# A graph layer on one core: TensorE's loop turned by one stage, its register loads inside layer 2, the prologue in another order

## The chip, the core and the metric

One core of a Trainium2 chip runs the whole kernel. TensorE does the matrix products and transposes (a weight load, then a matmul), ScalarE the activations and copies with rounding, VectorE elementwise work and statistics, GpSimd a few small steps, and SyncE's queue issues all DMAs. [...] The metric is the device time of one execution in microseconds; lower is better.

## The reference, cut to what matters

```python
h = jnp.maximum(_layernorm(x), 0.0)                     # x: 12500 x 128, float32
agg = jax.ops.segment_sum(edge_attr_48, dst, 12500)     # 200000 edges x 48, dst sorted
c = jnp.concatenate([h, agg], axis=1)
a = silu(c @ W1 + b1)                                   # 176 -> 256
a = silu(a @ W2 + b2)                                   # 256 -> 256
out = x + (h + (a @ W3 + b3))                           # 256 -> 128
```

## The kernel before, in words

**Tiles.** The nodes are cut into NT = 28 tiles of 448 (the last has 404), and the sorted edges into 391 groups of 512, fourteen to a tile. A group's edges belong to nodes near each other: at most a window of 42 nodes. Everything is float32; products by W1 and W2 are made of a high and a low part (`_hi`, `_lo`) that are rounded separately, so each needs three or two matmuls.

**Stages of a tile on TensorE.** `sum_tile` multiplies the edges of each group by a one-hot matrix (VectorE's `make_onehot`) into `stage`, 56 matmuls. ScalarE copies the sums (`stage_sums`). `place_batch` adds each group's 42 columns into the tile's PSUM bank at a column read from a register; VectorE's `carry_over` adds what hangs over from the tile before. `transposes` turns the normalised rows (`normalize` on ScalarE, after `load_stats`, `aggregate_stats`, `rstd_of`, `shift_of_norm`). `layer1`, `layer2` and `layer3` are the three products. `layer1` and `layer2` each work in two halves, m = 0 and 1, of 128 output columns, and write the same two PSUM banks `z`; so half m of `layer1` waits (`s_h2`, L982) until ScalarE has read half m of the `layer2` before it. `layer2` waits for `s_h1`, `s_h1_hi`, `s_h1_lo`.

**The loops.** Every engine runs `pipeline`: steps 1 to 3 unrolled, steps 4 to 21 in a hardware loop of two steps a turn (nine turns), steps 22 to 29 unrolled. In a step TensorE works on four tiles: `layer1(i-1)`, `sum_tile(i+1)`, `layer3(i-2)`, `transposes(i)`, `place_batch(i+1)`, `layer2(i-1)`. [...]

**Offsets.** `offset_row` in SBUF holds sixteen slots for each tile: the columns at which its groups are placed. `offsets_of(b)` (L908) loads tile b's fourteen (eleven for tile 0) into TensorE's registers with one TENSOR_LOAD. VectorE writes the row in two parts: the first (L664 to 666, signalled by `s_off0`) covers tiles 0 to 8.

**Prologue.** VectorE works out from the first edge of each group where the group goes (`placed`), and `rel_rows`, each edge's node against its group's middle. TensorE turns these (`turn_rows`), ScalarE copies them (`rel_of`, L431), then the one-hots can be made. `clear_carry(k)` (L426) zeroes parts of `agg_carry`, which `carry_over` needs whole. `where_invalid` (L268) has four engines load `any_invalid` after `s_off` and branch to a general path, which these inputs never take. SyncE loads x of tile t when `add_x(t-2)` has signalled `s_plain`.

**What the change touches**, beside TensorE's `step` (L1019) and prologue (L1035 to 1057): ScalarE's prologue (L448 to 453) and its end (L525, 526), its `step` (L506); VectorE's prologue (L691 to 699) and `step` (L827).

The order of TensorE's prologue:

```python
sum_tile(0, 0)
pe.wait_ge(s_off0, 1)
for c in range(1, ROWS): turn_rows(c)
pe.wait_ge(s_small, 1); pe.wait_ge(s_rel, ROWS)
...                                   # placed and invalid turned (L1043 to 1048)
sum_tile(1, 1)
transposes(0, 0)
first_offsets = offsets_of(0)
offsets = offsets_of(1)
where_invalid(pe, mybir.EngineType.PE, general_path)
place_batch(0, 0, first_offsets)
place_batch(1, 1, offsets)
pipeline(pe, step)
```

Of the kernel before, what the change touches and what calls it, by code (L numbers as in the profile page):

```python
# [33 lines left out]
def gnn_kernel(nc, x, dst, edge_attr, W1, b1, W2, b2, W3, b3, out):  # L34
# [16 lines left out]
    NT = -(-N // TILE)  # L51
# [5 lines left out]
    EARLY = 3  # L57
# [8 lines left out]
    SLOT = 16  # L66
# [17 lines left out]
    with ExitStack() as ctx:  # L84
# [192 lines left out]
        def has(i, lag, count):  # L277

            return not isinstance(i, int) or 0 <= i - lag < count
# [137 lines left out]
        def _(act):  # L417
# [30 lines left out]
            clear_carry(0)  # L448
            rel_of(0)
            stage_sums(0, 0)  # L450
            clear_carry(1)
            for c in range(1, ROWS):
# [53 lines left out]
            def step(i, parity):  # L506
                if has(i, 1, NT):
                    relu(i - 1)
                if isinstance(i, int) and i == 1:
                    clear_carry(2)  # L510
                if has(i, 1, NT):
                    split_agg(i - 1)
                if has(i, 1, NT - 2):
                    act.wait_ge(s_carried, i)
                    clear_bank(1 - parity)
                if has(i, 2, NT):
                    activate2(i - 2)
                if has(i, 1, NT):
                    activate1(i - 1)
                if has(i, 0, NT):  # L520
                    normalize(i, parity)
                if has(i, -1, NT):
                    stage_sums(i + 1, 1 - parity)

            stage_sums(1, 1)  # L525
            normalize(0, 0)
            pipeline(act, step)

        @block.vector
        def _(dve):  # L530
# [125 lines left out]
            def offsets_into(b, first, last, many=1):  # L656
                g0 = b * GPT - EARLY + first
                into = offset_row[:, b * SLOT:(b + many) * SLOT].rearrange("p (b k) -> p b k", k=SLOT)[:, :, first:last]
                return dve.tensor_copy(into, place_row[:, g0:g0 + many * (last - first)].rearrange(
                    "p (b k) -> p b k", b=many))  # L660
# [31 lines left out]
            weights_lo()  # L692
            dve.wait_ge(s_rel, ROWS)
            load_stats(1, 1)
            dve.wait_ge(s_stats, 2)
            aggregate_stats(1, 1)
            for half in range(2):
                make_onehot(2, 0, half)
            shift_of_norm(1, 1)

            def general_path():
# [30 lines left out]
                turn(0, gen_rel, g["ok1"], ALU.add)  # L732
                dve.wait_ge(s_onehot, 6)

# [92 lines left out]
            def step(i, parity):  # L827
                if has(i, 1, NT):
                    add_x(i - 1, 1 - parity)
                    carry_over(i - 1, 1 - parity)  # L830
                    relu_lo(i - 1)
                    agg_lo(i - 1)
                if has(i, -2, NT):
                    make_onehot(i + 2, parity, 0)
# [20 lines left out]
        def _(pe):  # L855
# [52 lines left out]
            def offsets_of(b):  # L908
                first, last = batch_of(b)
                _, offsets = nc.values_load_multi_w_load_instructions(  # L910
                    offset_row[0:1, bass.ds(b * SLOT + (first + EARLY), last - first)], engines=[mybir.EngineType.PE],
                    min_val=0, max_val=2 * BANK - WINDOW,
                    skip_runtime_bounds_check_because="valid groups lie within SLACK of their tile")
                return offsets
# [76 lines left out]

            def layer2(t):

                n = PER * nodes_p(t)
                pe.wait_ge(s_h1, M * t + M)
                for m in range(M):
                    cols = slice(m * P, (m + 1) * P)
                    for k in range(M):
# [3 lines left out]
                    for k in range(M):  # L1002
                        pe.wait_ge(s_h1_lo, M * t + k + 1)
                        mm = pe.matmul(z[:, m, 0:n], w2_hi[:, k, cols], h1_lo[:, k, 0:n],  # L1004
                                       start=False, stop=(k == M - 1))
                    mm.then_inc(s_z2, 1)

            def layer3(t):
# [10 lines left out]
            def step(i, parity):  # L1019

                if has(i, 1, NT):
                    layer1(i - 1)
                if has(i, -1, NT):
                    offsets = offsets_of(i + 1)
                    sum_tile(i + 1, 1 - parity)
                if has(i, 2, NT):
                    layer3(i - 2)
                if has(i, 0, NT):
                    transposes(i, parity)
                if has(i, -1, NT):  # L1030
                    place_batch(i + 1, 1 - parity, offsets)
                if has(i, 1, NT):
                    layer2(i - 1)

            pe.wait_ge(s_stage_clear, 1)  # L1035
            sum_tile(0, 0)
            pe.wait_ge(s_off0, 1)
            for c in range(1, ROWS):
                turn_rows(c)
            pe.wait_ge(s_small, 1)  # L1040
            pe.wait_ge(s_rel, ROWS)
# [3 lines left out]
            for c in range(FULL_ROWS):  # L1045
# [3 lines left out]
                      start=True, stop=True, skip_group_check=True).then_inc(s_smallT, 1)  # L1049
            sum_tile(1, 1)  # L1050
            transposes(0, 0)
            first_offsets = offsets_of(0)
            offsets = offsets_of(1)
            where_invalid(pe, mybir.EngineType.PE, general_path)
            place_batch(0, 0, first_offsets)
# [24 lines left out]
```

## Time and profile before

| what | value |
|---|---|
| median of 3 runs | 358.68 us (357.7 to 360.31) |
| the profiled execution | 358.91 us; span 357.1 us |
| TensorE matmuls / weight loads busy | 326.2 us (91%) / 296.9 us (83%) |
| VectorE / ScalarE / GpSimd busy | 266.5 (75%) / 214.4 (60%) / 42.4 us (12%) |
| DMA | 53.07 MB, mean 149 GB/s |
| mean granted TensorE clock | 0.981 of full |
| chain of waits, by line | sum_tile L937 21%, layer3 L1015 15%, place_batch L954 11% |

The span is the time from the first to the last instruction that the profiler saw; the execution's own time is 1.8 us longer. A busy share is of the span. Matmuls overlap in the array and their ends are modelled, so the start of the next weight load tells more of a gap than the end of a matmul does. An engine name with a q behind it (PEldq) is that engine's sequencer. A release (`<-`) names what ended an idle time; "issue" means that no semaphore of another engine did.

### The profile page before, as it was taken

To read this page: it belongs to the slowest core of one execution; us is meant where nothing else is said; L and a number is where in the kernel's file an instruction comes from. 1 tells how busy PE (TensorE), PEld (TensorE's weight loads), DVE (VectorE), ACT (ScalarE), POOL (GpSimd) and SP (SyncE) were. 2 spreads that over 40 slices of the span, in tenths; PEclk is the share of its full clock that TensorE was granted. 3 is DMA by queue.
4 is the path that set the end of the run, shared out by engine and by line. 5 is a ranking of instruction groups with operands and counts; after the bars stand their busy time and mean duration, and the time that the engine had idled before them with its cause. 6 is when DMAs were issued, how large, how long until landed. Compare 5 with 4: busy or idle time off the path is not lost.

```text
span 357.1 us, 13469 instructions
## 1 busy us (share of the span) xinstructions
PE 326.2 (91%) x5150; PEld 296.9 (83%) x5151; DVE 266.5 (75%) x638; ACT 214.4 (60%) x406; POOL 42.4 (12%) x44
## 2 busy tenths in 40 slices
PE   6654999999999999999999999999999999999985
PEld 5643888988898888988898889888898889888984
DVE  7881968978877797778777787879777877776462
ACT  8452675557656675567555765667555755567471
POOL 3041101111001110111001110111011101111000
PEclk9986799999999999999999999999999999999999
DMA  6984057733675356634674357534763456512111
GB/s 196 303 219 149 21 163 209 207 117 106 195 206 154 99 157 206 191 108 119 199 206 135 100 176 206 175 103 133 205 206 110 125 181 207 163 33 52 28 28 49
DMA packets 79194, 53.07 MB, mean 149 GB/s; under 512 B 2912, under 2 KB 78778, under 8 KB 79168
## 3 DMA queue, kind: packets, MB, share of 16 engines
q1 hardware_dynamic: 79168, 52.70, 51.2%
q8 instruction: 19, 0.31, 0.4%
q14 instruction: 7, 0.06, 0.1%
HBM read 46.29 MB, written 6.40 MB: 148 GB/s over the span
## 4 chain that ended last, share of the span: by engine, by line
PE 87%; issue 5%; ACT 4%; DVE 3%; POOL 0%; ACTq 0%; POOLq 0%; DVEq 0%
PE stage L937 21%; PE z L1015 15%; PE agg_ps L954 11%; PE z L1000 8%; PE z L1004 6%; PE z L1001 6%; PE z L983 3%; PE z L988 3%; PE z L984 3%; PE z L989 3%; PE z L985 3%; PE tp L967 3%; ACT xn L471 1%; ACT agg_carry L428 1%; DVE g_tilet L545 1%
## 5 line engine op out<-in xcount | busy, mean ns | idle before, releaser
L937 PEld LDWEIGHTS stage<-onehot,raw 128*48 128x48 f32 x3128 | 73.9, 126 | 19.7 <-issue 19.5
L937 PE MATMUL stage<-onehot,raw 128*48 128x42 f32 x3128 | 77.0, 215 | 10.0 <-issue 9.1
L633 DVE TENSOR_TENSOR onehot<-window,rel 128x1176 f32<-128x1176 f32 (+1 forms) x56 | 76.9, 1376 | 1.9 <-ACT rel L434 1.2
L403 POOL TENSOR_TENSOR rstd<-vareps,minus_half 112x4 f32<-112x4 f32 (+1 forms) x28 | 39.2, 1401 | 287.1 <-DVE vareps L617 287.1
L1015 PE MATMUL z<-w,h 128*112 128x128 f32 (+1 forms) x448 | 56.3, 278 | 1.4 <-ACT h L492 0.8
L1015 PEld LDWEIGHTS z<-w,h 128*112 128x112 f32 (+1 forms) x448 | 50.6, 176 | 3.4 <-issue 2.1
L824 DVE TENSOR_TENSOR out_t<-z,resid 112x512 f32<-112x512 f32 (+1 forms) x28 | 19.3, 691 | 41.5 <-PE z L1015 41.5
L492 ACT ACTIVATE h<-z,b2c 128x448 f32<-128x448 f32 (+1 forms) x56 | 35.4, 632 | 21.5 <-PE z L1004 20.3
L954 PE MATMUL agg_ps<-staged,ident 112*48 112x42 f32 x782 | 42.5, 219 | 4.8 <-issue 4.8
L954 PEld LDWEIGHTS agg_ps<-staged,ident 112*48 112x48 f32 x782 | 39.2, 129 | 8.7 <-issue 5.0
L479 ACT ACTIVATE hT_hi<-tp 128x448 fp32r<-128x448 f32 (+1 forms) x28 | 15.2, 542 | 51.6 <-PE tp L967 51.6
L471 ACT ACTIVATE xn<-x_t,nmr,rstd 112x128 f32<-112x128 f32 (+1 forms) x112 | 45.8, 479 | 0.0
L1000 PE MATMUL z<-h_hi,w_hi 128*128 128x448 f32 (+1 forms) x112 | 43.8, 391 | 0.0
L500 ACT ACTIVATE h<-z,b1c 128x448 f32<-128x448 f32 (+1 forms) x56 | 35.0, 625 | 12.8 <-PE z L989 12.8
L1001 PE MATMUL z<-h_hi,w_lo 128*128 128x448 f32 (+1 forms) x112 | 40.9, 365 | 0.0
L607 DVE BATCH_NORM_STATS2 stats<-x_t 112x6 f32<-112x128 f32 (+1 forms) x112 | 24.4, 280 | 20.8 <-DMA x_t<-in_x_dram 20.7
L798 DVE TENSOR_TENSOR h_lo<-h,h_hi 128x448 fp32r<-128x448 f32 (+1 forms) x56 | 33.2, 622 | 7.2 <-ACT h_hi L504 6.9
L485 ACT ACTIVATE agg_hilo<-agg 48x448 fp32r<-48x448 f32 (+1 forms) x28 | 16.2, 578 | 34.7 <-DVE agg L774 34.6
L504 ACT ACTIVATE h_hi<-h 128x448 fp32r<-128x448 f32 (+1 forms) x56 | 32.3, 576 | 1.8
L1004 PE MATMUL z<-h_lo,w_hi 128*128 128x448 f32 (+1 forms) x112 | 31.9, 366 | 0.0
L1000 PEld LDWEIGHTS z<-h_hi,w_hi 128*128 128x128 f32 x112 | 21.0, 187 | 2.6
L1004 PEld LDWEIGHTS z<-h_lo,w_hi 128*128 128x128 f32 x112 | 21.0, 188 | 1.8
(107 smaller groups left out, 404.7 us busy)
## 6 DMA issues: line engine op xcount, KB each, us to landing
raw<-in_edge_attr_dram SPq DMA_DIRECT2D x55, 672.0 KB, 5.5
x_t<-in_x_dram SPq DMA_DIRECT2D x27, 224.0 KB, 3.5
out_dram<-out_t SPq DMA_DIRECT2D x27, 224.0 KB, 3.6
dst_rows<-in_dst_dram SPq DMA_DIRECT2D x1, 512.0 KB
raw<-in_edge_attr_dram SPq DMA_DIRECT2D x1, 480.0 KB, 4.9
dst_rows<-in_dst_dram SPq DMA_DIRECT2D x1, 256.0 KB, 2.7
out_t<-in_L_gnn_W_dram SPq DMA_DIRECT2D x1, 256.0 KB, 8.1
x_t<-in_x_dram SPq DMA_DIRECT2D x1, 192.0 KB
```

What stands on the lines that cost most here:

```text
L403: pool.tensor_tensor(rstd[0:np_, parity], vareps[0:np_, :], minus_half[0:np_, :], ALU.pow).then_inc(s_rstd, 1)
L471: ln = act.activation(xn[0:np_, parity, q, :], x_t[0:np_, parity, q, :], ACT.Identity, bias=nmr[0:np_, parity, q:q + 1], scale=rstd[0:np_, ...
L492: act.activation(h2[:, m, 0:n], z[:, m, 0:n], ACT.Silu, bias=b2c[:, m:m + 1]).then_inc(s_h2, 1)
L500: act.activation(h1[:, m, 0:n], z[:, m, 0:n], ACT.Silu, bias=b1c[:, m:m + 1]).then_inc(s_h1, 1)
L633: return dve.tensor_tensor(onehot[:, slot, 0:n * PER, :], window[:, :].unsqueeze(1).broadcast_to([P, n * PER, WINDOW]), cols.unsqueeze(2). ...
L798: dve.tensor_tensor(h1_lo[:, m, 0:n], h1[:, m, 0:n], h1_hi[:, m, 0:n].bitcast(F32), ALU.subtract).then_inc(s_h1_lo, 1)
L937: mm = pe.matmul(stage[at:at + ED, pair * WINDOW:(pair + 1) * WINDOW], raw[0:rows, 2 * parity + half, k, j, :], onehot[0:rows, 2 * parity ...
L954: mm = pe.matmul(banks[0:ED, bass.ds(offset, WINDOW)], ident[0:ROW2 + ED, at:at + ED], staged[:, parity if k >= 0 else 1 - parity, group / ...
L1000: pe.matmul(z[:, m, 0:n], w2_hi[:, k, cols], h1_hi[:, k, 0:n], start=(k == 0), stop=False)
L1001: pe.matmul(z[:, m, 0:n], w2_lo[:, k, cols], h1_hi[:, k, 0:n], start=False, stop=False)
L1004: mm = pe.matmul(z[:, m, 0:n], w2_hi[:, k, cols], h1_lo[:, k, 0:n], start=False, stop=(k == M - 1))
L1015: mm = pe.matmul(z3[0:np_, q, :], h2[:, k, q * np_:(q + 1) * np_], w3[:, k, :], start=(k == 0), stop=(k == M - 1))
```

## The change

TensorE's step begins with what was the end of the step before: `layer2(i-2)`, with `offsets_of(i+1)` between its halves, then `layer1(i-1)`, `sum_tile(i+1)`, `layer3(i-2)`, `transposes(i)`, `place_batch(i+1)`. Step 1 has no layer2 and loads its offsets first. In the prologue both first loads of offsets stand behind `turn_rows`, and the branch stands ahead of `transposes(0)`. `offset_row` holds tile 0's values from slot 0 on, so that every tile is loaded from the start of its slots.

ScalarE: `clear_carry(1)` ahead of `stage_sums(0)`; `clear_carry(2)` and `normalize(0)` ahead of `stage_sums(1)`; `normalize` of the last tile at the end of step 26 in place of step 27. VectorE: of the one-hot of tile 2, the first half ahead of the statistics of tile 1, the second half, `shift_of_norm(1)` and `add_x(0)` inside step 1, behind `agg_lo(0)`.

```diff
@@ scalar, prologue
             rel_of(0)
+            clear_carry(1)
             stage_sums(0, 0)
-            clear_carry(1)
@@ scalar, step
-                if isinstance(i, int) and i == 1:
-                    clear_carry(2)
...
-                if has(i, 0, NT):
+                if has(i, 0, NT) and not (isinstance(i, int) and i == NT - 1):
                     normalize(i, parity)
                 if has(i, -1, NT):
                     stage_sums(i + 1, 1 - parity)
+                if isinstance(i, int) and i == NT - 2:
+                    normalize(i + 1, 1 - parity)
+
+            clear_carry(2)
+            normalize(0, 0)
             stage_sums(1, 1)
-            normalize(0, 0)
@@ vector, prologue
             def offsets_into(b, first, last, many=1):
                 g0 = b * GPT - EARLY + first
+                if b == 0:
+                    first, last = first - EARLY, last - EARLY
...
             dve.wait_ge(s_rel, ROWS)
+            make_onehot(2, 0, 0)
             load_stats(1, 1)
             dve.wait_ge(s_stats, 2)
             aggregate_stats(1, 1)
-            for half in range(2):
-                make_onehot(2, 0, half)
-            shift_of_norm(1, 1)
@@ vector, step
                 if has(i, 1, NT):
-                    add_x(i - 1, 1 - parity)
+                    first = isinstance(i, int) and i == 1
+                    if not first:
+                        add_x(i - 1, 1 - parity)
                     carry_over(i - 1, 1 - parity)
                     relu_lo(i - 1)
                     agg_lo(i - 1)
+                    if first:
+                        make_onehot(2, 0, 1)
+                        shift_of_norm(1, 1)
+                        add_x(0, 0)
@@ tensor, offsets_of
-                    offset_row[0:1, bass.ds(b * SLOT + (first + EARLY), last - first)], engines=[mybir.EngineType.PE],
+                    offset_row[0:1, bass.ds(b * SLOT, last - first)], engines=[mybir.EngineType.PE],
@@ tensor, layer2
-            def layer2(t):
+            def layer2(t, b):
...
+                offsets = None
                 for m in range(M):
+                    if m > 0 and b is not None:
+                        offsets = offsets_of(b)
...
+                return offsets
@@ tensor, step
+                if has(i, 2, NT):
+                    offsets = layer2(i - 2, i + 1 if has(i, -1, NT) else None)
+                elif has(i, -1, NT):
+                    offsets = offsets_of(i + 1)
                 if has(i, 1, NT):
                     layer1(i - 1)
                 if has(i, -1, NT):
-                    offsets = offsets_of(i + 1)
                     sum_tile(i + 1, 1 - parity)
...
-                if has(i, 1, NT):
-                    layer2(i - 1)
@@ tensor, prologue
             sum_tile(0, 0)
-            pe.wait_ge(s_off0, 1)
             for c in range(1, ROWS):
                 turn_rows(c)
+            pe.wait_ge(s_off0, 1)
+            first_offsets = offsets_of(0)
+            offsets = offsets_of(1)
...
             sum_tile(1, 1)
+            where_invalid(pe, mybir.EngineType.PE, general_path)
             transposes(0, 0)
-            first_offsets = offsets_of(0)
-            offsets = offsets_of(1)
-            where_invalid(pe, mybir.EngineType.PE, general_path)
             place_batch(0, 0, first_offsets)
```

The general path's wait for `s_onehot` goes from 6 to 5, as one fewer one-hot precedes it.

## Rows read from the trace of the kernel before

**Rows 1.** The chain that ended last, share of the span by engine.

```profile
PE 87%; issue 5%; ACT 4%; DVE 3%; POOL 0%; ACTq 0%; POOLq 0%; DVEq 0%
```

**Rows 2.** Waits of weight loads (total us, times, longest): 40 to 72, 72 to 270.5, 270.5 to 330.

```profile
PEld stage L937 <- issue: 1.4, 3, 0.6
...
PEld stage L937 <- issue: 14.7, 18, 0.8
...
PEld stage L937 <- issue: 2.5, 5, 0.5
PEld z L1015 <- issue: 1.0, 2, 0.6
```

**Rows 3.** Timeline of a loop step (start, length, engine, line): layer1's end to sum_tile.

```profile
117.45 0.63 ACT L492 ACTIVATE h<-z,b2c 128x448 f32<-128x448 f32 x1 [0.60 <-PE z L1004]
...
118.91 0.19 PEld L989 LDWEIGHTS z<-agg_hilo,w1e_lo 112*128 112x128 f32 x1
...
119.91 2.61 PEld L937 LDWEIGHTS stage<-onehot,raw 128*48 128x48 f32 x112 [0.81 <-issue]
```

**Rows 4.** Source line 910, 72 to 270 us (ns least/median/most, first and last start).

```profile
L910 PEldq TENSOR_LOAD <-offset_row x18: 1332/1337/1345, 72.0 to 268.5; - x18
```

**Rows 5.** Source line 995 and timeline: layer2 in a step without a branch.

```profile
L995 PEldq FUSED_REGOPS  x1: 51/51/51, 125.6 to 125.6; - x1
...
126.26 0.19 PEld L1000 LDWEIGHTS z<-h_hi,w_hi 128*128 128x128 f32 x1
...
127.39 0.19 PEld L1000 LDWEIGHTS z<-h_hi,w_hi 128*128 128x128 f32 x1
```

**Rows 6.** Source lines 995 and 262, timeline: layer2 in a step with a branch.

```profile
L995 PEldq FUSED_REGOPS  x1: 37/37/37, 114.0 to 114.0; - x1
...
L262 PEldq ALU_OP  x1: 32/32/32, 114.3 to 114.3; - x1
...
L262 PEldq COMPARE_BRANCH  x1: 215/215/215, 114.5 to 114.5; - x1
...
115.81 0.19 PEld L1000 LDWEIGHTS z<-h_hi,w_hi 128*128 128x128 f32 x1
```

**Rows 7.** DMA: instruction fetches 72 to 270; x tiles, whole span, us to landing.

```profile
q8 instruction: 3, 0.05, 0.1%
...
x_t<-in_x_dram SPq DMA_DIRECT2D x27, 224.0 KB, 3.5
```

**Rows 8.** Timeline of the prologue (idle time before and its releaser in brackets).

```profile
14.56 4.30 ACT L428 ACTIVATE agg_carry<-zeros 48x4928 f32<-48x4928 f32 x1
...
20.04 1.44 PE L1043 MATMUL z<-ident,g_placed 128*1 128x128 f32 x6 [4.09 <-ACT rel L434]
...
21.00 0.16 DVE L625 SCALAR_TENSOR_TENSOR nmr<-meanvar,rstd 112x4 f32<-112x4 f32 x1 [0.92 <-POOL rstd L403]
...
21.65 3.41 PE L937 MATMUL stage<-onehot,raw 128*48 128x42 f32 x112
...
24.95 2.67 DVE L633 TENSOR_TENSOR onehot<-window,rel 128x1176 f32<-128x1176 f32 x2
...
32.64 4.22 PE L954 MATMUL agg_ps<-staged,ident 112*48 112x42 f32 x50 [4.78 <-issue]
...
50.81 0.39 PE L937 MATMUL stage<-onehot,raw 128*48 128x42 f32 x9 [0.20 <-issue]
```

**Rows 9.** Stretches: busy (count) of PE, PEld, DVE, ACT, POOL; granted clock; DMA.

```profile
20.00:25.00 5.00, 4.96 (x126) 4.34 (x126) 3.42 (x19) 1.44 (x4) 1.43 (x2) 0.67 0.77 218
35.00:40.00 5.00, 4.91 (x32) 4.46 (x31) 4.29 (x10) 1.80 (x4) 0.00 (x0) 0.50 0.00 0
35.60:46.30 10.70, 10.38 (x172) 9.22 (x171) 9.64 (x24) 6.55 (x14) 1.31 (x1) 0.78 0.24 72
```

**Rows 10.** Source line 910, 27 to 32 us, as rows 4.

```profile
L910 PEldq TENSOR_LOAD <-offset_row x2: 1357/2093/2829, 27.3 to 30.2; - x2
```

**Rows 11.** Timeline of the tail: transposes of the last tile.

```profile
341.91 0.30 PE L967 MATMUL tp<-ident,xn 101*128 101x101 f32 x1 [1.24 <-ACT xn L471]
```

More of the change, by code:

```diff
@@ L732, in general_path @@
                 turn(0, gen_rel, g["ok1"], ALU.add)
-                dve.wait_ge(s_onehot, 6)
+                dve.wait_ge(s_onehot, 5)
                 turn(1, rel, g["shift"], ALU.subtract)
```

## The prediction

> **What bounds the kernel now.** I read the chain of waits first: 87% of the span is TensorE and 5% is "issue", with ScalarE and VectorE at 4% and 3% [rows 1]. So the end is set by TensorE's own stream, and only idle time inside that stream can be won. The list of TensorE's idle stretches comes next, taken from weight loads, since the modelled end of a matmul hides part of a gap. Inside the loop there is one cause: all 18 sum_tiles start late, 14.7 us together, 0.82 each [rows 2]. The same wait costs 1.4 us ahead of the loop and 2.5 us behind it. The timeline of one loop step says why. In layer1 the weights of m=1 wait for h2 of the step before, whose ACTIVATE ends at 118.08; its last weight load starts at 118.91; the next one, of sum_tile, would follow at about 119.11 and comes at 119.91 [rows 3]. Between them TensorE's sequencer runs one TENSOR_LOAD; the loop's eighteen take 1.34 us each [rows 4]. The sequencer can hand over matmuls well ahead of the array, but that wait for h2 has just used up its lead: only layer1's second half, five matmuls of 0.20 us, covers a load of 1.34 us plus the register operations around it. True cost 0.80 us a step (0.82 less the usual 0.02 between weight loads).
>
> Ahead of the loop the gaps are larger: 4.09 us before the placed rows are turned, released by rel; 4.78 us between transposes(0) and the first placing matmul [rows 8]. In the latter stand the two loads of offsets (2.83 and 1.36 us [rows 10]) and the branch on any_invalid. [...] In the tail transposes(27) wait 1.24 us for the last normalize [rows 11].
>
> **The loop.** Turning it alters no order among matmuls: layer2(i-1) was last in step i and is now first in step i+1. Two things move: the load of offsets goes between the two halves of layer2, and the loop's own branch goes ahead of layer2 instead of behind it.
>
> What covers the load there? In a step without a branch the register operation at the head of layer2 stands at 125.6 while the array is still placing; its first weight load is at 126.26, and that of m=1 is due at 127.39 [rows 5]. How fast matmuls pass the sequencer shows in the step with a branch: between the operation at layer2's head, 114.0, and the branch at 114.5 all twelve matmuls of layer2 went by [rows 6]. Half of them take at most 0.2 us. So the load starts near 125.6+0.05+0.2+0.15 = 126.0, ends at 127.35, and m=1 comes 0 to 0.15 late; I take 0.1. In a step with the branch, the loop's operations (an ALU_OP at 114.3, the branch from 114.5 for 0.22, one more behind it; 0.45 us) now stand before layer2's head: the load runs from 114.85 to 116.2, while m=1 was due at 115.81 [rows 6]; 0.6 late with its register operations. A pair of steps costs 0.7 in place of 1.6; nine pairs give **-8.1 us**. The waits of layer2 cost the sequencer nothing (h1, h1_hi and h1_lo of a tile are complete a whole sum_tile earlier), and the lead that the load no longer eats before sum_tile is kept by layer1, whose wait for h2 stays. Ends: no lateness at all -14.4; the whole 1.34 us bare in each step (1.34-0.80)x18 = +9.7. I stay near the rows of the sequencer, as they time the very place.
>
> Outside the loop addresses are constants and no branch stands near, so the load hides: sum_tile(4), the one of the three ahead of the loop that the prologue's sum below leaves over, **-0.5**, and five behind it, 2.5 less spacing, **-2.3** [rows 2]. Ends: nothing, and -3.9 with all of rows 2.
>
> **The prologue.** ScalarE's clear_carry(1), 4.30 us at 14.56, is what rel_of(1) to (3) waited for [rows 8]. Ahead of stage_sums(0) it fills time in which ScalarE idled anyway and ends near 14.1. rel is then ready at about 16.3, right behind the turned rows. TensorE now does its two loads here, from 13.7: 2.83+1.36 by the old rows, to 18.1. So L1043 starts at 18.1 in place of 20.04, and sum_tile(1) at 19.7. With 2.1 us of idleness in place of 4.1 I take the clock as staying full: the sum ends at 22.5 in place of 25.1. The branch waits for s_off, which waits for nmr(0) on VectorE's queue (21.16 [rows 8]) and the casts: 21.9, passed by 22.7. normalize(0), now ahead of stage_sums(1) and behind clear_carry(2) (1.4 us, in ScalarE's idle time), runs 21.2 to 22.85. Placing starts at 23.5 in place of 32.64. Then VectorE is late: behind its queue the statistics of tile 1 end at 25.0-0.5, plus one onehot of 1.38 moved ahead (the pair took 2.67 [rows 8]), plus 0.8 for its own branch: carry_over(0) starts at 26.7 in place of 35.6. Layer1(0) follows at 28.1. From there to layer1(1) VectorE is the bound. The old stretch 35.6 to 46.3 has 9.64 us of its work in 10.70 us [rows 9]; onehot(2,0,1), nmr(1) and add_x(0) move into it, 2.2 us, and add_x(0), now at 30.8, is what SyncE's queue waits for before it loads x of tile 2 (landing 3.5 us later [rows 7]); statistics and both h_lo stand behind that landing. I get hT_lo(1) at 41.2, and sum_tile(3) at 43.3 in place of 50.81 [rows 8]: **-7.5**. Ends: -3.5, if the clock drops as before and the first load's 2.83 us push the rest; -9.1, what placing itself gains.
>
> **The tail.** normalize(27) runs after stage_sums(27), about 331.0 to 332.6, just ahead of the next relu; transposes(27) then follow layer3 directly: **-1.3** [rows 11]. Ends 0 and -1.4.
>
> Sum: -8.1-0.5-2.3-7.5-1.3 = -19.7. The profiled execution took 358.91 us (span 357.1), 0.2 above the median 358.68, well inside the three runs. 358.91-19.7 = 339.2; I say **339**.
>
> **Rules against it.** Rows show one load of fourteen registers at 1.34 us, and one of eleven at 2.83 us [rows 4, 10]. [...] Rows also show three instruction blocks fetched in 72 to 270 us, for nine branches of which eight jump back [rows 7]: no fetch at each. [...]
>
> **Rivals.** *A, slower:* in its new place, with the array's queue full, the load takes what the first one took, 2.83 us. Lateness grows by 1.49 in each of 18 steps: 339.2+26.8 = 366. It decides from a load of about 2.4 us. For it: one such row, and none of a load over a full queue. Against: the eighteen of the loop [rows 4]. 4%. *B, the gap only moves:* the load waits for the matmuls queued before it, so layer2's m=1 comes 0.8 late each step: 339.2+8.1 = 347. For: it is exposed where it stands now, and the rows don't show it anywhere else. Against: the branch at 114.5 ran with placing unfinished. 10%. *C, the branch shows:* fetch stalls behind the loop reach 0.6 us, the longest of layer3 there [rows 2]; nine of them: 344.6. 8%. *D, prologue given back:* VectorE or the clock leaves 3.5 of 7.5: 343. For: VectorE has almost no idle time there. 13%. *E, nothing of it acts* (the tile ahead is not waited for where I think): 358.7, 2%. My own case (335 to 342) has 63%.
>
> The range 334.5 to 346 holds my case, C and D: 84 in 100, less what falls outside the spread of each. A measurement tells about 1% from no change (3.6 us): faster 0.94, same 0.02, slower 0.04.
>
> **What would show it.** Weight loads of sum_tile in the loop follow layer1's at once; L1000 of m=1 shows idle time near 0.1 and 0.6 in alternation, period about 10.9 and 11.2 in place of 11.57. Placing starts near 23.5, sum_tile(3) near 43; the clock stays at its higher level between 20 and 40 us. transposes(27) show no wait. Wrong would be: TENSOR_LOAD rows far over 1.34; an idle row of L1000 of 0.8 in each step; VectorE or a DMA releasing TensorE in the loop.

## The result and the profile after

The changed kernel takes **356.99 us** (355.38 to 359.06), the one before beside it on the same chips 359.62 (357.7 to 360.83), twenty runs each: ratio 0.9928, 95% interval 0.9909 to 0.9947. It is 0.7% faster, where the forecast was 339 us and at least 1% faster; the prediction was wrong. The profiled execution took 355.8 us (span 354.0), 3.1 less than before, where the sum had 19.7.

The page of after: its span, and the chain of waits by engine.

```profile
span 354.0 us, 13451 instructions
...
PE 83%; issue 8%; DVE 5%; POOL 2%; ACT 1%; POOLq 0%; DVEq 0%; ACTq 0%
```

Against [rows 1], "issue" has risen from 5 to 8%: TensorE waits more, not less, for its own sequencer. GpSimd, new on the chain, stands mostly for `rstd_of` (L403) of the first three tiles, 6.2 us together.

The waits of weight loads in after's loop, 60 to 268 us (total us, times, longest):

```profile
PEld z L1010 <- issue: 13.8, 18, 1.2
PEld stage L944 <- issue: 5.2, 17, 0.3
```

and its loads of offsets in the same stretch (ns least/median/most):

```profile
L917 PEldq TENSOR_LOAD <-offset_row x18: 1812/1930/2169, 64.2 to 262.9; - x18
```

[Rows 2] had 14.7 us, all of it at sum_tile. Of that 5.2 stayed where it was, 0.31 a step, and 13.8 now stand ahead of layer2's second half (L1010 is the old L1000). A load's row gives its source line (L917 is the old L910), its count, its least, median and longest time, and its first and last start. The load itself has grown from 1.34 [rows 4] to 1.93 us. A pair of steps of after, weight loads:

```profile
104.34 2.60 PEld L944 LDWEIGHTS stage<-onehot,raw 128*48 128x48 f32 x112 [0.31 <-issue]
...
112.89 0.19 PEld L1010 LDWEIGHTS z<-h_hi,w_hi 128*128 128x128 f32 x1 [1.09 <-issue]
...
116.36 2.60 PEld L944 LDWEIGHTS stage<-onehot,raw 128*48 128x48 f32 x112 [0.32 <-issue]
...
124.34 0.19 PEld L1010 LDWEIGHTS z<-h_hi,w_hi 128*128 128x128 f32 x1 [0.53 <-issue]
...
127.83 0.26 PEld L944 LDWEIGHTS stage<-onehot,raw 128*48 128x48 f32 x8 [0.31 <-issue]
```

The lateness alternates as forecast (more in the step with the loop's branch), but is 1.09 and 0.53 in place of 0.6 and 0.1. The pair takes 23.49 us; before it was 23.13 (96.78 to 119.91).

A ledger by the first weight load of sum_tile(3), of sum_tile(22) and of sum_tile(27), and the end of the span, read from the timelines (us):

| kernel | start to sum(3) | sum(3) to sum(22) | to sum(27) | to the end | span |
|---|---|---|---|---|---|
| before | 50.78 | 219.38 | 57.49 | 29.47 | 357.1 |
| after | 46.79 | 221.53 | 56.85 | 28.83 | 354.0 |
| difference | -3.99 | +2.15 | -0.64 | -0.64 | -3.1 |
| forecast | -7.5 | -8.1 | -2.8 (with sum(4)) | -1.3 | -19.7 |

### The profile page after: what moved, and what is told of

The parts are those of the page before. It is cut to its first block, busy times and chain, and to the rows that moved or that the text cites. A ratio compares the mean times of both kernels' runs of the same rounds, so it can differ in the third digit from the quotient of the medians.

```text
span 354.0 us, 13451 instructions
## 1 busy us (share of the span) xinstructions
PE 331.5 (94%) x5150; PEld 296.2 (84%) x5151; DVE 267.5 (76%) x638; ACT 211.7 (60%) x406; POOL 39.8 (11%) x44
## 4 chain that ended last, share of the span: by engine, by line
PE 83%; issue 8%; DVE 5%; POOL 2%; ACT 1%; POOLq 0%; DVEq 0%; ACTq 0%
PE stage L944 19%; PE z L1026 15%; PE agg_ps L961 10%; PE z L1010 9%; PE z L1014 6%; PE z L1011 6%; PE z L990 3%; PE z L995 3%; PE z L992 3%; PE z L996 3%; PE z L991 3%; PE tp L974 3%; POOL rstd L403 2%; DVE onehot L634 1%; DVE farthest L576 1%
## 5 line engine op out<-in xcount | busy, mean ns | idle before, releaser
L944 PE MATMUL stage<-onehot,raw 128*48 128x42 f32 x3128 | 78.0, 216 | 0.2 <-DVE onehot L634 0.2
L403 POOL TENSOR_TENSOR rstd<-vareps,minus_half 112x4 f32<-112x4 f32 (+1 forms) x28 | 36.6, 1307 | 285.9 <-DVE vareps L618 285.9
L492 ACT ACTIVATE h<-z,b2c 128x448 f32<-128x448 f32 (+1 forms) x56 | 35.2, 631 | 32.8 <-PE z L1014 32.3
L1010 PE MATMUL z<-h_hi,w_hi 128*128 128x448 f32 (+1 forms) x112 | 45.9, 410 | 7.8 <-issue 7.2
L799 DVE TENSOR_TENSOR h_lo<-h,h_hi 128x448 fp32r<-128x448 f32 (+1 forms) x56 | 34.3, 624 | 14.3 <-ACT h_hi L504 13.9
L1010 PEld LDWEIGHTS z<-h_hi,w_hi 128*128 128x128 f32 x112 | 20.9, 187 | 18.5 <-issue 16.3
L990 PE MATMUL z<-hT_hi,w1x_hi 128*128 128x448 f32 (+1 forms) x56 | 21.2, 379 | 2.4 <-ACT h L492 2.1
```

Source lines behind the costliest of these rows:

```text
L403: pool.tensor_tensor(rstd[0:np_, parity], vareps[0:np_, :], minus_half[0:np_, :], ALU.pow).then_inc(s_rstd, 1)
L492: act.activation(h2[:, m, 0:n], z[:, m, 0:n], ACT.Silu, bias=b2c[:, m:m + 1]).then_inc(s_h2, 1)
L799: dve.tensor_tensor(h1_lo[:, m, 0:n], h1[:, m, 0:n], h1_hi[:, m, 0:n].bitcast(F32), ALU.subtract).then_inc(s_h1_lo, 1)
L944: mm = pe.matmul(stage[at:at + ED, pair * WINDOW:(pair + 1) * WINDOW], raw[0:rows, 2 * parity + half, k, j, :], onehot[0:rows, 2 * parity ...
L1010: pe.matmul(z[:, m, 0:n], w2_hi[:, k, cols], h1_hi[:, k, 0:n], start=(k == 0), stop=False)
```

## The experiments

Unless a count says otherwise, "loads" are the loop's eighteen loads of offsets, and every ratio is to the kernel before on the same chip.

### The place of the load

**Behind both halves of layer2** (after, otherwise unchanged).

```diff
-                    if m > 0 and b is not None:
-                        offsets = offsets_of(b)
...
-                return offsets
+                return offsets_of(b) if b is not None else None
```

> The load of offsets stands between layer2 and layer1 in place of between layer2's halves. Both theories say that the load was not covered where the change put it, and differ in why it takes 1.8 to 2.2 us there and not 1.34. Traffic (the load shares its way to SBUF with the transfers in flight at that moment): still 1.8 to 2.1 us here, as the same transfers are in flight. Queue (it is slowed by what stands in TensorE's queue): longer, since six more matmuls stand ahead of it. By either it is hidden, because the sequencer would wait there for hT_lo and h2 anyway until about 2.6 us after layer2's last matmul is handed over: no idle row of layer2's m=1, period of the loop near 11.1 us, 341 us in all. If covering it is impossible (the array waits wherever the load stands), 355 to 359.

Measured: **343.61 us** (342.7 to 345.23), ratio 0.9578 (0.953 to 0.9626). Its loads in the loop (60 to 260 us):

```profile
L917 PEldq TENSOR_LOAD <-offset_row x18: 1767/1900/2070, 63.6 to 251.8; - x18
```

The waits of weight loads there, the only row over 0.3 us:

```profile
PEld stage L944 <- issue: 5.5, 18, 0.3
```

And the timeline, two sum_tiles in a row:

```profile
101.64 2.60 PEld L944 LDWEIGHTS stage<-onehot,raw 128*48 128x48 f32 x112 [0.31 <-issue]
...
112.72 2.60 PEld L944 LDWEIGHTS stage<-onehot,raw 128*48 128x48 f32 x112 [0.31 <-issue]
```

The load is as long as in after, but nobody waits for it; every step, with or without the branch, takes 11.08 us. One step shows what covers it: the load runs from 108.13 to 110.16 while all twelve weight loads of layer2, already handed over, run from 108.00 to 110.34, and the h2 that layer1 waits for is written at 110.17. Between the halves only six stand ahead of it. And the 0.31 ahead of sum_tile is still there though no load is near: it isn't the load's. So what the load exposed before was 219.4 less 19 x 11.08 = 8.9 us in nineteen steps, 0.47 each, and not the 0.80 of the forecast. The time expected was 341, some 2.6 us under the median.

**Ahead of sum_tile again**, with all else of after.

```diff
-                    offsets = layer2(i - 2, i + 1 if has(i, -1, NT) else None)
-                elif has(i, -1, NT):
-                    offsets = offsets_of(i + 1)
+                    layer2(i - 2, None)
                 if has(i, 1, NT):
                     layer1(i - 1)
                 if has(i, -1, NT):
+                    offsets = offsets_of(i + 1)
```

> The turned loop and the new prologue and tail stay; the load stands between layer1 and sum_tile again, where it was before the change. Traffic: 1.34 us again, as no transfer is in flight at that moment; sum_tile's weights late by 0.8 us a step; the prologue and tail alone remain, 353 to 355 us. Queue: 1.34 us as well. If the branch ahead of layer2 costs by itself, steps with a branch stay longer than the others and the time is 356 or more.

Measured: 354.95 us (354.66 to 356.73), ratio 0.9896 (0.9851 to 0.9941). The loads of its loop:

```profile
L917 PEldq TENSOR_LOAD <-offset_row x18: 1333/1338/1345, 69.0 to 266.0; - x18
```

The waits there:

```profile
PEld stage L944 <- issue: 15.1, 18, 1.0
```

The loop is the old one (219.9 us from sum(3) to sum(22)). Prologue and tail together are worth 1.0%, some 3.7 us; moving the load between the halves lost what after lacks to this version.

**The turned loop alone**, load between the halves, prologue and tail as before.

> TensorE's loop as after the change, prologue and tail as before it. If the loop lost about 0.18 us a step by the change and the prologue and tail won about 5 us, this is slower than the kernel before: 360 to 363 us. If the loop neither lost nor won, 358 to 359.

Measured: 362.06 us (360.65 to 362.81), ratio 1.0067 (1.0042 to 1.0093). Its loads, the loop's eighteen and the one ahead of them:

```profile
L910 PEldq TENSOR_LOAD <-offset_row x19: 1840/1909/2161, 58.7 to 268.8; - x19
```

The waits of layer2's second half there:

```profile
PEld z L1003 <- issue: 13.3, 18, 1.2
```

So the loop's edit as made is a loss. 2.1 us of it stand in the loop (221.5). sum_tile(3) also starts at 52.8 in place of 50.8, but that isn't the edit's: the kernels below that keep the old loop and prologue have it between 52.0 and 52.7 too. Its cause isn't shown.

### What lengthens the load

In after SyncE issues the store of a finished tile 0.3 to 0.9 us ahead of the load; before it was 4.2 to 4.4 us ahead, by the timelines. Three kernels shrink one kind of transfer each, three change the store's time. SyncE's queue issues the load of x behind the store (in after 0.8 to 1.0 us, at 110.87 behind 109.90), so whatever moves the store moves it too; the kernel with small x tells the two apart.

**Small stores:** after, of 112 partitions only two are written out; the rest of `out` isn't.

```diff
-                for a, b in ([(0, TP)] if np_ == TP else [(0, 96), (96, np_)]):
+                for a, b in ([(0, 2)] if np_ == TP else [(0, 2), (96, 98)]):
```

> The kernel after, but each store writes 2 of its 112 partitions, so most of the output is not written. Traffic by stores alone (reads of SBUF): the loads of offsets fall to 1.34 us and layer2's m=1 comes 0.55 us less late. Traffic of any kind: they stay at 1.6 us or more, since edges and x are still in flight. Queue: no change, 1.8 to 2.1.

Measured (one run): 346.15 us. Its loads:

```profile
L917 PEldq TENSOR_LOAD <-offset_row x19: 1337/1475/1641, 66.2 to 267.0; - x19
```

The waits ahead of layer2's second half:

```profile
PEld z L1010 <- issue: 4.0, 14, 0.4
```

**Small x** (two partitions from tile 2 on) and **small edges** (two partitions from tile 4 on); both compute with what is left in the buffers.

```diff
-                for a, b in ([(0, TP)] if np_ == TP else [(0, 96), (96, np_)]):
+                for a, b in ([(0, TP if isinstance(t, int) and t < 2 else 2)] if np_ == TP else [(0, 2), (96, 98)]):
```

> The kernel after, but from tile 2 on only 2 partitions of x are loaded (the output is wrong for that). If stores alone slow the load of offsets (their reads of SBUF): loads stay at 1.8 to 2.0 us. If x has a share of it: 1.4 to 1.7.

> The kernel after, but from tile 4 on only 2 partitions of the edges are loaded (the sums are wrong for that). Stores and x remain. If stores alone slow the load: it stays at 1.8 us or more. If it takes edges and stores together, since the transfers queue up behind each other and fill the engines: down to 1.34 to 1.5, and the time near 345.

Measured (one run each): 353.75 and 353.84 us. They are some 3 us under after, which wasn't followed up; the loads are as in after. The loads with small x:

```profile
L917 PEldq TENSOR_LOAD <-offset_row x18: 1808/1919/2180, 63.2 to 261.8; - x18
```

The loads with small edges:

```profile
L918 PEldq TENSOR_LOAD <-offset_row x18: 1851/1910/1944, 63.8 to 261.8; - x18
```

Of the three only the store matters. Now its time.

**Before, the store held** until the first half of the next layer2.

```diff
                 sp.wait_ge(s_out, t + 1)
+                if has(t, 0, NT - 1):
+                    sp.wait_ge(s_z2, M * (t + 1) + 1)
```

> The kernel before with one more wait: each store starts only when the first half of the next tile's layer2 is done, some 2.3 us later, so that it is in flight while the offsets are loaded at the kernel before's place. If stores in flight slow the load wherever it stands: 1.34 us becomes 1.6 to 2.0, sum_tile's weights come later by as much, 0.3 to 0.6 us a step, 365 to 370 us. If the new place itself slowed it (placing or layer2 on the array): 1.34 us stays, 359.

Measured (one run): 359.75 us. SyncE's stores in the timeline:

```profile
106.26 0.36 SPq L320 DMA_DIRECT2D out_dram<-out_t  x1
...
117.80 0.36 SPq L320 DMA_DIRECT2D out_dram<-out_t  x1
```

The loads that follow them by 1.9 us:

```profile
L912 PEldq TENSOR_LOAD <-offset_row x2: 1339/1343/1347, 108.1 to 119.7; - x2
```

No effect at 1.9 us, although some 470 packets of the store (512 B each) ran during each load. The two kernels that decide move the store further.

**After, the store held** by the same line, which there puts it behind the load.

> The kernel after, with SyncE's store of a tile held until the first half of the next tile's layer2 is done (a wait on s_z2), so that it is issued behind TensorE's load of offsets and no longer 0.3 to 0.9 us ahead of it. Theory (a store just issued slows the load): the loads of the loop fall from 1.8-2.0 to 1.34 us, the lateness of layer2's second half from 0.53 and 1.08 us to about 0 and 0.45, 1.1 us a pair, 9 pairs: about 347. Rival (the place between the halves of layer2, with the array's queue full, slows it): the loads stay at 1.8 to 2.0 us and the time at 357 or above.

Measured: **346.35 us** (345.84 to 348.61), ratio 0.9644 (0.9618 to 0.967). The loads of its loop:

```profile
L919 PEldq TENSOR_LOAD <-offset_row x18: 1333/1340/1352, 65.6 to 257.3; - x18
```

The waits there (L1012 is layer2's second half, L992 layer1's first):

```profile
PEld stage L946 <- issue: 5.5, 18, 0.3
PEld z L992 <- issue: 3.3, 9, 0.4
PEld z L1012 <- issue: 3.0, 8, 0.4
```

**Before, the store held** one half longer (`+ 2` for `+ 1`), which puts it 0.6 to 0.9 us ahead of the load.

> The kernel before, with the store held until the second half of the next tile's layer2 is done, so that it is issued some 0.3 us ahead of the load of offsets in place of 4.2. Theory (a store just issued slows the load): the loop's eighteen loads rise from 1.34 to about 1.9 us, sum_tile's wait from 0.82 to 1.35, 18 x 0.55 = +10: about 369. Rival (place and queue matter, not the store): loads 1.34 us, 359.

Measured: **373.83 us** (372.41 to 374.55), ratio 1.0408 (1.037 to 1.0446). Its stores in the timeline:

```profile
109.51 0.36 SPq L320 DMA_DIRECT2D out_dram<-out_t  x1
...
121.82 0.36 SPq L320 DMA_DIRECT2D out_dram<-out_t  x1
```

The loads just behind these two, and those of the whole loop:

```profile
L912 PEldq TENSOR_LOAD <-offset_row x2: 1914/1918/1923, 110.4 to 122.5; - x2
...
L912 PEldq TENSOR_LOAD <-offset_row x18: 1840/1904/1923, 61.8 to 268.2; - x18
```

The waits of its loop:

```profile
PEld stage L939 <- issue: 20.6, 18, 1.4
PEld z L985 <- issue: 5.9, 9, 0.8
```

Both expectations of the store held, both of the rival (place, full queue) fell: with the store away, the load between the halves is 1.34; with the store close, the load in its old place is 1.90. In nine of the steps layer1's first half now comes 0.8 late (L985) and sum_tile 0.8 in place of 1.4; why the wait splits so was not followed up. The time is 4.8 us over the expected 369, but the loop grew by 11.1 us (230.4 against 219.4), near the expected 10: the rest lies outside it, 1.2 ahead of sum_tile(3) and 2.2 from sum_tile(22) to sum_tile(27).

The same shows inside single kernels. In the version with the branch moved (further down) one store outside the loop came late, 0.6 us behind the start of its load. That load took 1.34 us between neighbours of 2.05 and 1.91:

```profile
L917 PEldq TENSOR_LOAD <-offset_row x1: 1336/1336/1336, 284.9 to 284.9; - x1
...
285.54 0.35 SPq L318 DMA_DIRECT2D out_dram<-out_t  x1
```

Two more kernels have one such load each, 1.34 us, the store 0.9 and 1.1 us behind its start; with a store only 0.2 us behind it (old prologue, load behind layer2), a load took 1.62.

**Sixteen registers** in place of eleven to fourteen, load ahead of sum_tile (the row is zeroed first).

```diff
-                    offset_row[0:1, bass.ds(b * SLOT, last - first)], engines=[mybir.EngineType.PE],
+                    offset_row[0:1, bass.ds(b * SLOT, SLOT)], engines=[mybir.EngineType.PE],
```

> As e2, but sixteen registers are loaded each time in place of fourteen or eleven (the last two are not used; the row is zeroed first). In the kernel before, the load of the last tile had sixteen and took 1.11 us against 1.34 for fourteen. If sixteen is what is fast: 1.11 in each step, sum_tile's weights earlier by 0.23 us a step, 5 us less than e2, about 350. If the last one was fast for another reason: 1.34 to 1.5, 355 to 358.

Measured: 348.99 us (348.14 to 349.17), ratio 0.9706 (0.9684 to 0.9728); against the same kernel with fourteen, 354.95, some 6 us. The loads of its loop:

```profile
L917 PEldq TENSOR_LOAD <-offset_row x18: 1102/1105/1112, 68.9 to 261.8; - x18
```

The waits there:

```profile
PEld stage L944 <- issue: 11.0, 18, 0.7
```

Two registers more make the load 0.23 us shorter: 4.1 of the gain is this, in the waits.

**Sixteen registers behind layer2.**

> The kernel after with the load behind both halves of layer2 and sixteen registers loaded each time in place of eleven to fourteen. Theory: the load is covered there, so a shorter one wins nothing in the loop: 343.6, within 1 us. Rival: what still costs about 0.3 us ahead of each sum_tile is TensorE's sequencer coming late, which a load shorter by 0.3 to 0.8 us would mend: 338 to 340.

Measured: 344.11 us (342.71 to 346.73), ratio 0.957 (0.9538 to 0.9602), as with fourteen there: once covered, its length is worth nothing, and the 0.3 ahead of sum_tile isn't the load's. sum_tile is the one stage whose matmuls the kernel gives a `tile_position`; whether changing to that form costs the 0.3 us no run here tested.

### The prologue

**Old prologue and tail, load behind layer2.**

> The kernel of the second experiment's kind with the best loop and the old prologue and tail: turned loop, load of offsets behind both halves of layer2, ScalarE's, VectorE's and TensorE's prologue and ScalarE's last normalize as before. If the two parts add up, it stands above the version with the new prologue by what the old prologue cost over the slow loop (362.1 against 357.0, 5.1 us): about 348.5. Rival: a faster loop meets a later start of x and statistics, and the difference shrinks to 3 or less: about 346.

Measured: 349.64 us (349.04 to 350.81), ratio 0.9732 (0.9704 to 0.976), 6.0 above the version with the new ones. So the parts add up: new prologue and tail are worth 5 to 6 us over a turned loop (362.06 against 356.99, 349.64 against 343.61), and 4 over the loop of before.

**No branch on TensorE** (the load behind layer2; the general path, never taken, is left out of TensorE's stream).

> As e1, but TensorE doesn't load any_invalid and doesn't branch: its general path is left out (these inputs never take it). In the kernel after, transposes(0) stop for 2.1 us in their middle behind that branch. If the stall is the fetch of instructions behind the branch: it is gone, placing starts 2 to 2.5 us earlier than in e1, and the time is 2 to 4 us less, 340 to 342. If it is something else at that moment (ScalarE's rows, transfers): it stays, and the time is 0.5 us less at most.

Measured: 341.04 us (340.21 to 342.17), ratio 0.9488 (0.9451 to 0.9524). Its timeline:

```profile
23.35 0.60 PE L974 MATMUL tp<-ident,xn 112*128 112x112 f32 x4 [1.09 <-ACT xn L471]
23.88 2.99 PE L961 MATMUL agg_ps<-staged,ident 112*48 112x42 f32 x50
```

**The branch behind transposes(0)**, where it once stood.

> The kernel after with the load behind both halves of layer2, and TensorE's branch put back behind transposes(0), where it stood before. Theory (TensorE pays a fetch of instructions of about 2.1 us behind that branch, wherever it stands): the two transposes that now wait 2.3 us run at once and the first placing matmuls wait instead, ending within 0.7 us of now: 343.0 to 343.6. Rival (the fetch is hidden once the transposes are out, as the sequencer is ahead of the array): placing starts near 23.9 us in place of 26.4, as in the version without a branch, 341.

Measured: 343.35 us (343.09 to 345.47), ratio 0.957 (0.9523 to 0.9616), the same as with it ahead. Its timeline:

```profile
23.35 0.60 PE L974 MATMUL tp<-ident,xn 112*128 112x112 f32 x4 [0.57 <-ACT xn L471]
26.05 4.22 PE L961 MATMUL agg_ps<-staged,ident 112*48 112x42 f32 x50 [2.10 <-issue]
```

Here the branch's own row takes the 2.1 us. In the kernel before the same branch, eight microseconds later, took 0.36:

```profile
L274 PEldq COMPARE_BRANCH  x1: 2060/2060/2060, 23.7 to 23.7; - x1
...
L274 PEldq COMPARE_BRANCH  x1: 359/359/359, 32.0 to 32.0; - x1
```

So a stall follows the branch on either side of transposes(0), and goes when the branch does; but only where the branch comes early. The traces of all the kernels say more:

- In the ten kernels with the new prologue and the branch, at 22.1 to 23.7 us, the stall lasts 2.1 to 3.4 us. It ends 2.5 to 2.8 us behind the start of one fetch of a 16 KB block of instructions, whether that fetch starts at 23.0 us or, as in the latest, at 24.5.
- In the six with the old prologue the branch comes at 32.0 to 33.3 us, 7.7 to 9.7 us behind that fetch. It takes 0.36 to 0.45 and the next instruction follows at once.
- In the kernel of this experiment the fetch starts at 23.1, 0.6 us ahead of the branch, and it is there at 23.2 without the branch too. So the branch doesn't ask for the block; it seems to reach the place where the block is needed before it has come.

That it is a wait for instructions rests on these times; no run moved the fetch by itself. What the stall costs at the end is between 0.6 us (the profiled spans, 341.0 and 340.4) and 2.6 (the medians).

**Small edges in the kernel before**, from tile 2 on, for the first load's 2.83 us [rows 10].

> The kernel before, but from tile 2 on only 2 partitions of the edges are loaded (the sums are wrong for that). Its first load of offsets, eleven registers in 2.83 us, ran while edges landed. If these slowed it: 1.2 to 1.5 us now. If the fetch of instructions or a first-time cost did: 2.5 us or more again, or the same with the time somewhere beside it.

Measured (one run): 359.91 us; the two loads ahead of the loop:

```profile
L911 PEldq TENSOR_LOAD <-offset_row x2: 1355/2090/2825, 28.6 to 31.5; - x2
```

Still 2.83 us, with no packet in flight in the trace: not traffic. Its cause stays open. The new prologue's 1.53 us differs in two things, place and slot: the old load starts at slot 3 of tile 0's sixteen, the new one at slot 0. No run took them apart.

## Why the prediction was wrong, step by step

**What bounds it** was right: TensorE's stream, with its sequencer as the cause of the gaps. The two large terms of the sum failed, the loop's and the prologue's.

**The loop, -8.1: +2.1.** Two steps of it failed, and a third held in size only.
- *"the load of offsets ... 1.34 us".* The load was priced by the rows of its old place, where the store had been issued 4.2 us earlier. Between the halves of layer2 it runs 0.3 to 0.9 us behind the store, and takes 1.93. I listed what the load would stand behind on its own engine and not what another queue issues at that moment. With the store (and the x behind it) out of its way the kernel takes 346.35 in place of 356.99, 10.6 us by the medians; by the profiles it is 7.2 in the loop and 1.5 in the steps behind it. This term is the largest.
- *"True cost 0.80 us a step (0.82 less the usual 0.02 ...)".* Some 0.31 of it belongs to sum_tile's start and stays whatever stands ahead; so at most 8.9 us were to be had in the loop, not 14.4. Where it comes from is open; it is there in every kernel whose load stands elsewhere. The trace of before had a sign of it: ahead of sum_tile(27), whose load took 1.11 us in place of 1.34, the wait is still 0.32.
- *The lead.* With the load at 1.34 layer2's second half waits 0.4 in the steps with the branch (forecast 0.6) and not at all in the others (forecast 0.1); there layer1's first half waits 0.4 instead (L992), which the forecast didn't have. Together the loop is 3.9 us longer than with the load covered (214.3 against 210.4), where the forecast's lateness came to 6.3. So the size was near, the place half right, and the loop would have gained 5.1 us (214.3 against 219.4 from sum(3) to sum(22)); what lacks to 8.1 comes from the 0.31 a step that was never the load's.

**Rival A** had the right variable and the wrong cause: it let the load grow through the full queue, to 2.83. The cause was another queue. **Rival B** gave nearly the measured wait, 0.77 a step, by a mechanism that the shorter load in the same place excludes: it was near by luck. Of the 16.6 us by which the sum missed, 10.2 lie in the loop.

**The prologue, -7.5: -4.0.** It went as forecast up to the branch: the turn of the placed rows starts at 17.35 (forecast 18.1), sum_tile(1) ends at 22.8 (22.5). Then the timelines of TensorE, and of VectorE and GpSimd:

```profile
23.35 0.41 PE L974 MATMUL tp<-ident,xn 112*128 112x112 f32 x2 [0.56 <-ACT xn L471]
25.89 0.53 PE L974 MATMUL tp<-ident,xn 112*128 112x112 f32 x2 [2.12 <-issue]
26.35 4.23 PE L961 MATMUL agg_ps<-staged,ident 112*48 112x42 f32 x50
...
36.14 0.87 DVE L608 BATCH_NORM_STATS2 stats<-x_t 112x6 f32<-112x128 f32 x4 [1.49 <-DMA x_t<-in_x_dram]
...
38.31 3.14 POOL L403 TENSOR_TENSOR rstd<-vareps,minus_half 112x4 f32<-112x4 f32 x1 [11.18 <-DVE vareps L618]
...
41.49 0.16 DVE L626 SCALAR_TENSOR_TENSOR nmr<-meanvar,rstd 112x4 f32<-112x4 f32 x1 [0.90 <-POOL rstd L403]
...
44.57 0.44 PE L990 MATMUL z<-hT_hi,w1x_hi 128*128 128x448 f32 x1 [1.51 <-ACT h L492]
```

and the stretches behind the stall (columns as rows 9; the clock is the third number from the end):

```profile
25.00:30.00 5.00, 4.11 (x48) 3.84 (x48) 1.64 (x10) 0.56 (x2) 1.01 (x1) 0.53 0.65 199
30.00:35.00 5.00, 4.72 (x22) 3.74 (x22) 4.58 (x7) 2.29 (x5) 0.00 (x0) 0.50 0.07 18
```

- *"passed by 22.7 ... Placing starts at 23.5"*: the branch passes, but the instructions behind it come 2.1 us late; placing starts at 26.35. The rows of before had no such stall to warn me: of their gap of 4.78 us [rows 8] the two loads of offsets fill 27.26 to 31.60, and the branch, at 32.02, takes 0.36. The stall came with the earlier branch, and the sum had no term for it. In the prologue a fetch goes with it: the stall ends 2.5 to 2.8 us behind the start of a block's fetch. But in the one kernel whose fetch starts ahead of the branch (23.1 against 23.7 us), the branch can't have forced it. The loop's own branches are no case of it: every step of the covered version takes 11.08 us, with a branch or without, and in after no block of instructions was fetched between 82.9 and 279.8 us. I had weighed fetches behind branches for the loop only [rows 7].
- *"the clock as staying full"*: this was my estimate, and no run shows a full clock throughout sum_tile(1) behind 2.1 us of idle time. Behind a wait of 1.01 us ahead of the placed rows the granted clock of after is 0.62 in 18 to 20 us, 0.50 in 20 to 21 and 0.56 in 21 to 22, that of the covered version, behind the same wait, 1.00 throughout; in after, behind the idle 2.1 us of the stall it is 0.53 and 0.50 from 25 to 35 us. In the version without the branch placing takes 2.99 us in place of 4.23, and sum_tile(2) starts at 31.99 in place of 34.85.
- *VectorE as the bound behind placing*: right in kind. rstd(2) on its path takes 3.14 us where the median one takes 1.2; VectorE had waited 0.9 us for a slow one before, too (rstd(1), 3.36 us), but off the path. hT_lo(1) comes at 42.8 (forecast 41.2).
- *sum_tile(3) 2.1 us behind hT_lo(1)* (43.3 less 41.2): it is 4.0. The last of the rows above shows why: layer1(1) waits 1.51 us for ScalarE's h (L492). In its stream `agg_hilo` comes ahead of h, and there ScalarE had stood 3.83 us, waiting for VectorE's agg of tile 1. The forecast followed VectorE and left out what ScalarE holds back behind it.

The version without the branch shows how little of a lead survives. At layer1(1) it is 2.2 us ahead of the version with it, 41.96 against 44.16. But there it had waited 2.16 us, not 1.45, and its ten matmuls run at a granted clock of 0.55, 3.76 us, against 1.00 and 2.20. At sum_tile(3) 0.6 us of the lead is left (45.72 against 46.36).

**Rival D** (prologue given back, by VectorE or the clock, 3.5 left out of 7.5) is what happened, at 13%. **Rival C** put the branch's fetch behind the loop's branches, where there is none. The 0.6 us it was priced by, a wait of layer3 in before, ends at 308.47 us, 2.8 us behind the start of a block's fetch at 305.68.

**The tail, -1.3: -0.7.** transposes(27) wait for nothing now, but layer1(27), next in the stream, does:

```profile
338.08 0.51 PE L974 MATMUL tp<-ident,xn 101*128 101x101 f32 x4
341.65 0.42 PE L990 MATMUL z<-hT_hi,w1x_hi 128*128 128x404 f32 x1 [0.60 <-ACT h L492]
```

It waits 0.60 us for ScalarE's activation of layer2's product (h, L492). **The steps outside the loop, -2.8: -0.6**: the same load, the same store ahead of it (L1010 waits 2.1 us in four of them, sum_tile 0.3 in each of six).

Two small slips in the sum itself: five waits of 2.5 us less spacing of 0.02 each are 2.4, not 2.3, and lateness of 0.1 and 0.6 gives periods of 10.9 and 11.4, not 11.2. Neither matters here.

The range missed because its widening went to causes that I could name (a branch, VectorE, a full queue); it priced the load's length by rows from one surrounding, and its far value, 2.83, by a row with another cause.

## What to carry over

- A load of registers must be priced by a row with the same neighbours: the same load took 1.34 us in one place and 1.93 in the other. Before you move one, write down what all other queues issue in the microsecond ahead of its new place.
- Hide a sequencer's work where the array has matmuls in hand and the sequencer's next wait is for data, not where its lead over the array is thin: behind both halves of layer2 the same load, 1.90 us long, costs nothing, 343.6 us, 4.2% below the kernel before.
- Before counting a gap as won, look for one that has no cause of its own: a gap that stays when everything ahead of it is early isn't the work you mean to move (here 0.31 us ahead of each sum_tile).

## What the runs showed of the hardware

- A load of fourteen registers from SBUF takes 1.34 us, but 1.8 to 2.2 (once 2.3) when a store of 224 KB has been issued 0.1 to 1.0 us ahead of it. With a store 1.9 us or more ahead, or 0.6 us or more behind its start, it is 1.34. Without most of x or of the edges it stays at 1.92 and 1.91 (one run each); with a store of two partitions it is 1.34 to 1.64. That the store's issue does it is shown from both sides; through what is open.
- Sixteen registers load in 1.11 us, fourteen in 1.34, with no store close ahead.
- The first load of the row, eleven registers, takes 2.83 us with the old prologue and 1.53 with the new; the 2.83 stay with no packet in flight; open.
- The branch over the general path stalls TensorE for 2.1 to 3.4 us where it comes between 2.2 us ahead of and 0.6 us behind the start of the fetch of a block of instructions, and the stall ends 2.5 to 2.8 us behind that start. 7.7 to 9.7 us behind it the branch takes 0.36 to 0.45. The loop's backward branches cost no stall: every step of the version with the load covered takes 11.08 us, with a branch or without.
